# Second half of the first layer's states, its normed rows and the frequency matrix issued inside the cell's steps, with a floor of idle matmuls per step

## What was changed

The stage ahead of the cell now makes states for the first 128 times of all eight sequences only, keeping the running sums. States of the second 128 times, the normed rows u and their bias, the frequency matrix and the next mixer's small exponentials are issued inside the cell's steps; the products that turn the second half's states into the cell's given sums move from steps 4 to 7 to steps 84 to 87. Between steps with real matmuls the order of TensorE has idle matmuls where it had none, and the scan products of the first half are pairs of tiles. In the last two layers the order strings differ, and transposes and row products are issued tile by tile. The diff, cut to its core:

```diff
         "tensor": (
-            "22201wwwwww2wwwwww222222wwwwww2wwwwww2wwwwww2wwwwww2wwwwww2wwwwww2wwwwww2wwwwww2wwwwww2wwwwww2wwwwww"
+            "22210wwwwww210wwwwww2wwwwww2wwwwww2w11w211ww2www0w2000wwww21ww21ww2w0w20ww2wwwwww2wwwwww2wwwwww2wwww"
...
-            "ww2wwwwww2wwwwww2wwwwww2wwwwww2wwwwww2wwwwww2wwww020002wwwwww2002111210w20121121www2wwwwww2wwwwww2ww"
-            "wwww2wwwwww2wwwwww2wwwwww2ww00200ww2ww0w20020www2w0wwwww2002111w210w21121120021002002002002002002002"
-            "0021121121121121121121121121121121021121121121121020020020020020020020020020020020020020020020020020"
-            "02002002002012102002012112112112112112112112112112112112112112000201w2000201w211210w2www121121www2ww"
...
+            "ww20ww21ww20ww20ww20ww20ww20ww20ww20ww20ww20ww20ww20ww20ww21ww21ww20ww20ww20ww20ww21ww20ww21ww21ww21"
+            "ww21ww21ww21ww21ww21ww21ww21ww21ww21ww21ww21ww21ww21ww21ww21ww21ww21ww21ww21ww21ww21ww21ww20ww20ww21"
...
+        self.u_scales = sb("l0_scales", STREAMS, TURNS, 5, GT)
+        self.sums_kept = sb("l0_sums_kept", B)
...
+def place(n, half):
+    return slice(2 * GT * n + half, 2 * GT * (n + 1), 2)
+def tile(n, half, j):
+    return 2 * (GT * n + j) + half
+def cols(j):
+    return slice(j * P, (j + 1) * P)
+def first_layer(nc, m, n, half, bufs, signals, fine=False):
+    stats, mv, xn, xnT, bd, cs, turn_bank, ball_bank = bufs
+    var_ready, rstd_ready, step, scale_ready, xn_ready, xnT_ps, xnT_ready, ball_ps, states_ready = signals
+    nrm = m.u_scales[:, n, half]
+    by_batch = lambda ap: ap.rearrange("p (b t) -> p b t", b=GT)
+    along = lambda table: table[:, half * P:(half + 1) * P].unsqueeze(1).broadcast_to([P, GT, P])
+    def gpsimd(pool):
+        yield from Stage(pool, var_ready, 1).wait()
+        nc.gpsimd.tensor_tensor(nrm[:, 2:4, :], nrm[:, 0:2, :], m.W("half_power").unsqueeze(1).broadcast_to([P, 2, GT]),
+                                ALU.pow).then_inc(rstd_ready, 1)
+    def scalar(act):
+        yield from Stage(act, xnT_ps, 1).wait()
+        nc.scalar.activation(xnT, turn_bank[:, :], ACT.Identity, scale=m.W("ng"), bias=m.W("nb")).then_inc(xnT_ready, 1)
+    def tensor(pe):
+        yield from Stage(pe, xn_ready, 1).wait()
+        for j in range(GT):
+            if fine and j:
+                yield
+            last = nc.tensor.transpose(turn_bank[:, cols(j)], xn[:, j, :], m.W("ident"))
+        last.then_inc(xnT_ps, 1)
+        yield from Stage(pe, xnT_ready, 1).wait()
+        nc.tensor.matmul(ball_bank[:, 0:2 * P], m.W("BwT"), xnT[:, 0:2 * P], start=True, stop=True)
+        if fine:
+            yield
+        nc.tensor.matmul(ball_bank[:, 2 * P:], m.W("BwT"), xnT[:, 2 * P:], start=False, stop=True, skip_group_check=True)\
+            .then_inc(ball_ps, 1)
+    def vector(dve):
+        v = nc.vector
+        s = Stage(dve, step, 4)
+        yield from mean_var(v, s, stats, mv, nrm[:, 0, :], lambda j: m.x[:, tile(n, half, j), :], fine)
+        v.tensor_scalar(nrm[:, 1, :], mv[:, :, 1], 1.0 + EPS, EPS * EPS, ALU.mult, ALU.add).then_inc(var_ready, 1)
+        yield from Stage(dve, rstd_ready, 1).wait()
+        for j in range(GT):
+            if fine and j:
+                yield
+            last = v.tensor_scalar(xn[:, j, :], m.x[:, tile(n, half, j), :], mv[:, j, 0:1], nrm[:, 3, j:j + 1],
+                                   ALU.subtract, ALU.mult)
+        last.then_inc(xn_ready, 1)
+        v.scalar_tensor_tensor(out=nrm[:, 4, :], in0=mv[:, :, 0], scalar=-1.0, in1=nrm[:, 2, :], op0=ALU.mult,
+                               op1=ALU.mult).then_inc(scale_ready, 1)
+        yield from Stage(dve, ball_ps, 1).wait()
+        yield from s.step(v.scalar_tensor_tensor(out=by_batch(bd), in0=by_batch(ball_bank[:, :]), scalar=m.W("Bb"),
+                                                 in1=along(m.ainv), op0=ALU.add, op1=ALU.mult))
+        for j in range(GT):
+            if fine and j:
+                yield
+            b = GT * n + j
+            last = v.tensor_tensor_scan(cs[:, cols(j)], m.W("ones")[:, 0:1].broadcast_to([P, P]), bd[:, cols(j)],
+                                        m.sums_kept[:, b:b + 1] if half else 0.0, ALU.mult, ALU.add)
+        yield from s.step(last)
+        v.tensor_tensor(m.states[:, :].rearrange("p (t b) -> p b t", b=B)[:, GT * n:GT * (n + 1), half * P:(half + 1) * P],
+                        by_batch(cs), along(m.apow), ALU.mult).then_inc(states_ready, 1)
+        if half == 0:
+            v.tensor_copy(m.sums_kept[:, GT * n:GT * (n + 1)], by_batch(cs)[:, :, P - 1]).then_inc(states_ready, 1)
+        s.end()
+    return dict(gpsimd=gpsimd, scalar=scalar, tensor=tensor, vector=vector)
...
+FIRST_LAYER = ["var_ready", "rstd_ready", "step", "scale_ready", "xn_ready", "xnT_ps", "xnT_ready", "ball_ps", "states_ready"]
...
+            bufs = (sb("bn", GT, 6), sb("mv", GT, 2), sb("xn", GT, D), sb("xnT", GC)[:, :], sb("b", GC)[:, :],
+                    sb("cs", GC)[:, :], *banks)
+            streams.append(first_layer(nc, m, n, 0, bufs, sems(nc, ctx, *[f"l0_{x}{n}" for x in FIRST_LAYER])))
...
-                by_turns(lambda n: part(turn, n))
+            by_turns(lambda n: streams[n]["gpsimd"](pool))
...
-            A(m.bias_rows[:, 0, :], into_bank[:, 2 * P + 2:3 * P + 2], ACT.Copy)
-            A(m.bias_rows[:, 1, :], dft_banks[2][:, P:2 * P], ACT.Copy)
...
+            A(m.bias_rows[:, :, :].rearrange("p k d -> p (k d)"), bias_bank[:, 0:2 * P], ACT.Copy)
+            by_turns(lambda n: streams[n]["scalar"](act))
...
     CHUNKS, SPAN = S // BT, 512 // B
     WARM_N = 272
+    DFT, AHEAD = 16, 84
...
         def ahead(k, g):
             if k >= 2:
+                for ready in half_states:
+                    pe.wait_ge(ready, 1)
                 pe.wait_ge(given_ready, 2 * (k - 2) + g + 1)
             nc.tensor.matmul(bulk[2 * (k % 2) + g][:, :], m.into[:, g, :], m.states[:, k * 512:(k + 1) * 512],
                              start=True, stop=True).then_inc(bulk_ps, 1)
+        cos, sin = m.W("dft_cos"), m.W("dft_sin")
+        transform = {DFT: (negated, 0, m.W("wr"), cos, None), DFT + 1: (None, 0, m.W("wi"), sin, None),
+                     DFT + 2: (None, 1, m.W("wr"), sin, None), DFT + 3: (None, 1, dft[:, 0, :], cos, halves),
+                     DFT + 8: (halves_copied, 2, dft[:, 1, :], cos, None), DFT + 9: (None, 2, dft[:, 2, :], sin, freq_sum)}
         ahead(0, 0)
         ahead(0, 1)
         yield
...
             nc.tensor.matmul(bank[:, c:c + B], m.ffH[:, :], h, start=False, stop=True, skip_group_check=True)
             nc.tensor.matmul(bank[:, c + B:c + 2 * B], m.gateH[:, :], h, start=False, stop=True,
                              skip_group_check=True).then_inc(sums_ready, 1)
-            if 4 <= t < 8:
-                ahead(2 + (t - 4) // 2, t % 2)
+            if AHEAD <= t < AHEAD + 4:
+                ahead(2 + (t - AHEAD) // 2, t % 2)
+            elif t in transform:
+                wait, out, lhsT, rhs, signal = transform[t]
+                if wait is not None:
+                    pe.wait_ge(wait, 1)
+                ins = nc.tensor.matmul(dft_bank[:, cols(out)], lhsT, rhs, start=(t == DFT), stop=True, skip_group_check=True)
+                if signal is not None:
+                    ins.then_inc(signal, 1)
     def gpsimd(pool, turn):
         if turn:
...
         t.memset(still[:, :], 0.0).then_inc(still_ready, 1)
         t.memset(m.moe[:, :, :], 0.0).then_inc(zeros_ready, 1)
         s = Stage(pool, fold_step, 0)
+        yield
+        pool.wait_ge(abar_ready, 1)
+        pool.wait_ge(a1_inv_ready, 1)
...
             if t < 2:
                 take(1, t)
-            elif 6 <= t < 10:
-                take(2 + (t - 6) // 2, t % 2)
+            elif AHEAD + 2 <= t < AHEAD + 6:
+                take(2 + (t - AHEAD - 2) // 2, t % 2)
+            elif t == 4:
+                act.wait_ge(m.late, 32)
+                A(m.a1[:, :], m.W("A1"), ACT.Exp).then_inc(a1_ready, 1)
+            elif t == 5:
+                A(col[:, 0:1], m.W("dt1"), ACT.Exp).then_inc(dt_step, 1)
+            elif t == 6:
+                act.wait_ge(dt_step, 1)
+                A(col[:, 1:2], col[:, 0:1], ACT.Copy, scale=-1.0).then_inc(dt_step, 1)
+            elif t == 7:
+                act.wait_ge(dt_step, 2)
+                A(m.abar1[:, :], m.a1[:, :], ACT.Exp, scale=col[:, 1:2]).then_inc(abar_ready, 1)
+            elif t == 8:
+                act.wait_ge(bound_ready, 1)
+                A(m.expA3[:, :], bounded[:, :], ACT.Exp).then_inc(exp_ready, 1)
+            elif t == 9:
+                A(dft[:, 0, :], m.W("wi"), ACT.Copy, scale=-1.0).then_inc(negated, 1)
+            elif t == DFT + 5:
+                act.wait_ge(halves, 1)
+                A(dft[:, 1:3, :].rearrange("p k d -> p (k d)"), dft_bank[:, 0:2 * P], ACT.Copy).then_inc(halves_copied, 1)
+            elif t == DFT + 11:
+                act.wait_ge(freq_sum, 1)
```

(116 more changed lines are left out.)

190 lines of the change are left out of this document (71 added, 119 removed).

## What the kernel has to compute

```python
# x: B=8 sequences, S=256 times, D=128
u = layernorm(x)
xn = layernorm(u) * norm_g + norm_b
A_pow = sigmoid(A_log) ** arange(S)[:, None]
states = A_pow * cumsum((xn @ B_w.T + B_b) / maximum(A_pow, 1e-8), axis=time)
ssm_out = states @ C_w.T + C_b
def step(h, xt):                                  # 256 times, one after another
    cat = concatenate([xt, h])
    ff1, ff2 = tanh(cat @ ff1_w.T + ff1_b), tanh(cat @ ff2_w.T + ff2_b)
    t_i = sigmoid((cat @ ta_w.T + ta_b) * 0.1 + (cat @ tb_w.T + tb_b))
    return ff1 * (1 - t_i) + t_i * ff2
cell = scan(step, 0, ssm_out)
x = x + layernorm(u + cell @ out_w.T + out_b)
x = x + layernorm(real(ifft(fft(layernorm(x)) @ w_freq)) + bias)
# then: a diagonal state-space mixer, an expert layer, and two more layers
```

## Where the time went without the edit

| what | value |
|---|---|
| median of 3 runs | 1078.05 us (1077.35 to 1086.32) |
| the profiled execution | 1079.61 us, span 1077.8 us |
| mean granted TensorE clock | 0.803 of full speed |
| busy: PE, VectorE, ScalarE, GpSimd | 786.3, 571.3, 292.5, 173.9 us |
| idle matmuls | 946, 140.4 us of PE, 283 ns each |
| tanh and step operation of the cell | 256 each, 184 and 168 ns |

### Its profile

One profiled execution on the slowest core, in us unless ns is written; L12 is line 12 of the kernel. 1 busy time (PEld: TensorE's weight loads), 2 busy tenths in 40 slices (PEclk: granted clock), 3 DMA queues, 4 the chain that ended last, 5 costly groups with the idle time before them and its releaser, 6 DMA issues. The chain is left out here.

```text
span 1077.8 us, 12135 instructions
## 1 busy us (share of the span) xinstructions
PE 786.3 (73%) x4317; PEld 579.1 (54%) x4318; DVE 571.3 (53%) x2088; ACT 292.5 (27%) x825; POOL 173.9 (16%) x191
## 2 busy tenths in 40 slices
PE   3399999999999477214377086586599967989773
PEld 2168888888888322212255044444467544676532
DVE  3512222469654699676022355655504686665786
ACT  3231311243222300100122063173132344423440
POOL 3110000120000300101657301201210211212110
PEclk9989999999987689556689586596577886869865
DMA  6030000000000000230122300000000000000000
GB/s 240 0 101 1 2 1 2 2 1 1 2 1 12 11 0 1 61 135 8 43 19 24 84 0 1 1 1 0 1 0 1 1 1 0 1 20 0 1 1 19
DMA packets 20878, 21.55 MB, mean 20 GB/s; under 512 B 1481, under 2 KB 17385, under 8 KB 20561
## 3 DMA queue, kind: packets, MB, share of 16 engines
q1 hardware_dynamic: 17106, 18.17, 5.0%
q0 software_dynamic: 3712, 2.61, 1.8%
HBM read 14.65 MB, written 6.12 MB: 19 GB/s over the span
## 5 line engine op out<-in xcount | busy, mean ns | idle before, releaser
L538 PE MATMUL warm_bank<-warm_operand 128*128 128x272 bf16 x946 | 140.4, 283 | 0.0
L638 DVE SCALAR_TENSOR_TENSOR cell_outputs<-cell_tanh 128x8 f32<-128x8 f32 x256 | 42.9, 168 | 159.3 <-ACT cell_tanh L612 157.1
L538 PEld LDWEIGHTS warm_bank<-warm_operand 128*128 128x128 bf16 x946 | 95.5, 112 | 12.7
L612 ACT ACTIVATE cell_tanh<-cell_bank 128x16 f32<-128x16 f32 x256 | 47.1, 184 | 201.9 <-PE cell_bank L576 198.6
L576 PE MATMUL cell_bank<-cell_outputs,gate_rec 128*128 128x8 f32 x510 | 95.8, 260 | 0.0
L575 PEld LDWEIGHTS cell_bank<-cell_outputs,ff_rec 128*128 128x128 f32 x510 | 78.8, 193 | 25.2 <-DVE cell_outputs L638 5.2
L575 PE MATMUL cell_bank<-cell_outputs,ff_rec 128*128 128x8 f32 x510 | 88.3, 245 | 1.1 <-DVE cell_outputs L638 0.7
L695 POOL TENSOR_TENSOR mid_scales<-mid_scales,full_params 128x4 f32<-128x4 f32 x24 | 24.1, 1010 | 352.6 <-DVE mid_scales L358 352.6
L576 PEld LDWEIGHTS cell_bank<-cell_outputs,gate_rec 128*128 128x128 f32 x510 | 79.9, 198 | 0.0
L695 POOL TENSOR_TENSOR l_scales<-l_scales,full_params 128x4 f32<-128x4 f32 x36 | 37.5, 1043 | 216.9 <-DVE l_scales L358 216.8
L761 PE MATMUL l_bank<-full_params,l_xn 128*128 128x128 f32 x64 | 15.2, 384 | 66.9 <-ACT l_xn L745 66.9
(11 more groups left out here) (422 smaller groups left out, 1584.4 us busy)
## 6 DMA issues: line engine op xcount, KB each, us to landing
work_then_expert_weights<-in_W_dram SPq DMA_DIRECT2D x2, 2048.0 KB, 10.9
full_params<-in_full_params_dram SPq DMA_DIRECT2D x1, 3299.0 KB, 16.7
expert_sums<-moe_sum SPq DMA_DIRECT2D x2, 1024.0 KB, 5.4
spread_params<-in_spread_params_dram SPq DMA_DIRECT2D x1, 1156.0 KB, 15.4
token_rows<-routed_rows SPq DMA_DIRECT2D x4, 272.0 KB, 2.4
moe_sum<-expert_sums SPq DMA_DIRECT2D x4, 256.0 KB, 4.4
_normed_then_moe_sum_odd<-expert_sums SPq DMA_DIRECT2D x4, 256.0 KB, 4.6
out_dram<-residual SPq DMA_DIRECT2D x4, 256.0 KB, 2.3
```

What stands on the lines that cost most here:

```text
L538: nc.tensor.matmul(warm[:, 0:WARM_N], still[:, 0:P], still[:, 0:WARM_N], start=True, stop=True)
L612: A(act_out[:, t % 2, :], banks[t // BT % 2][:, c:c + 2 * B], ACT.Tanh).then_inc(tanh_ready, 1)
L638: v.scalar_tensor_tensor(out=m.mixed[:, t * B:(t + 1) * B], in0=act_out[:, t % 2, B:2 * B], scalar=1.0, in1=act_out[:, t % 2, 0:B], op0=AL ...
```

## On the chip

Change in run time: -3.8%.

The changed kernel takes 1039.9 us (median of 10 runs, 1032.3 to 1043.1); the kernel before took 1083.4 us (median of 10 runs, 1072.8 to 1138.5). The ratio is 0.962, with a 95% interval of 0.958 to 0.966; it leaves out executions over 1.5% above the fastest of their kernel, which only the kernel before has here, so it is not the quotient of the two medians. The profiled execution took 1041.7 us, its span is 1039.9 us and the mean granted clock 0.818. Idle matmuls went from 946 to 1119.

A forecast was written before the change was run, and what follows sets the result against it. Serial chains were taken to bound the kernel: the first layer ahead of the cell, 256 round-trip steps, then the second half's tail and later layers. Sum: 1078 - 25 + 4 - 5 = 1052 us, 1036 to 1066 in 8 of 10 cases.

The forecast's parts named there:

- the main step: Ahead of the cell: serial first-layer work leaves the path to the first step, which should start some 25 us earlier.
- The cell should start some 25 us earlier: Start to the cell's first step: second turn, normed rows and frequency matrix leave this place, some 25 us less.
- both terms: Ahead of the cell: 23.3 us from last states product to frequency matrix move into steps; without normed rows about 2 more go.
- I allow 4 us: Cell steps: moved VectorE and ScalarE operations mostly fit gaps of about 0.9 us; 4 us added for those that don't.
- I expect 5 us of it back: Late cell steps: the clock falls to 0.72 and 0.50, 7 us lost; least work per step returns 5 us.
- the forecast's two terms: Cell steps: 4 us added for moved operations that don't fit, 5 us taken off for the clock kept up late.
- The finer yields and reorderings of the last layers I count as zero: Last layers: finer yields and reorderings change the time by zero.
- The tail after the cell stays: Second half's tail after the cell: its time does not change.

## Looking back

### Why the prediction was right, and where a size was wrong

The kernel became 3.8% faster (ratio 0.962; medians 1039.9 us and 1083.4). The forecast was 1052 us, 26 less than the 1078 known then, with 1036 to 1066 as the range: the main step was right, and the gain was larger than forecast, about 41 us by the ratio. The main cause is serial work taken from ahead of a chain of 256 steps: the first layer's second half of time, its normed rows and the frequency matrix no longer stand before the first step. The first step's result came at 36.5 us instead of 61.5, 25.0 of the 37.9 us between the two profiled spans, and the steps that took the work in did not get longer by it (255 of them in 284.4 us instead of 288.7). With the second half's states alone put back ahead of the cell the kernel took 1057.0 us, 17.1 more, and its steps were no shorter (284.6 us against 284.4). The other 8 us of the 25, from the normed rows and the frequency matrix, are read from the traces and were not undone on their own.

- "The cell should start some 25 us earlier": 25.0 measured, and both terms as predicted. The copy of the transposed rows starts at 20.0 us instead of 22.0, and everything between the first states product and the frequency matrix, 23.3 us, is gone from that place.
- "I allow 4 us" for moved operations that don't fit the gaps: too much. The first 18 steps, which hold all of the second half's states, took 20.0 us, 1.11 each against 1.09 in a plain stretch, about 0.4 us in all; six steps with the frequency matrix's products took 1.13 each, some 0.2 us more. The longest moved operation, 1.09 us on VectorE, lay in a step of 1.08 us. (The forecast works out the plain step as 18 steps per 20 us, which is 1.11; the 1.09 it uses is what the trace of before shows from one step to the next, so no term changes.)
- "I expect 5 us of it back": near the end of the cell of before the clock fell to half, which the forecast read as 7 us lost, and a least work in every step was to give 5 us back. The sign held, and the steps took 4.3 us less in all, where the forecast's two terms together give 1. But the sum treated the idle matmuls as a small extra, and in the changed kernel they are a condition of the whole gain. Without the 253 of them that stand beside real products in the later steps, the changed kernel took 1103.0 us, 63.1 more: the granted clock was near 0.50 from 196 to 376 us and a step took 1.71 us instead of 1.11. All 253 left at once, so which of them are needed is open. In the kernel before, the fall was short, some 17 us near 315 to 332; with added idle matmuls, five in the router's steps there, the one trace shows no fall. The cell then took 286.7 us, only 2 less, since the added work lengthens steps at full clock too (7 to 9 steps in 10 us), and the kernel took 0.996 of its time (0.992 to 1.000).
- "The finer yields and reorderings of the last layers I count as zero" is the step that failed. The last layer took 295.4 us instead of 306.1 in the two profiles. Put back alone, the old order of the last two layers cost the changed kernel 4.7 us (1044.6 us); alone in the kernel before, the new order gave 0.995 of its time (0.989 to 1.000). Neither is far from noise, but the traces point the same way: the last layer took 295.8 to 306.1 us in four traces with the old order, at granted clocks of 0.76 to 0.79, and 295.4 to 296.8 in four with the new, at 0.81. So some 5 us are most likely the order's, and the rest of the 10.7 fits the last layer's own scatter in the old order. The forecast gave no reason for putting the term at nothing.
- "The tail after the cell stays": 104.3 us after, 102.8 before.

The terms as measured give 25 us ahead of the cell, about 4 in its steps and about 5 in the last layers, 34 in all. The ratio 0.962 of 1083.4 us is 41 us, with 37 to 45 in its interval. What is left, some 3 to 11 us, is not settled. About 2 us are only that the profiled execution of the changed kernel (1041.7 us) was slower than its median. One trace speaks for the cell of before: with only the last layers changed, the same cell code had a second fall of the clock at 201 to 221 us and took 294.1 us instead of the 288.7 of the profiled execution, and no trace of the changed kernel with its floor shows a fall. How often the cell of before has that was not measured. Its executions do scatter with the clock: of those beside the experiments one took 1069.6 us at a mean granted clock of 0.814 and another 1087.9 at 0.784, while the changed kernel's twelve took 1032.3 to 1043.1 at 0.818 to 0.831. In which stage that clock is lost, their times alone do not show.

### What to carry to other kernels

A chain of short round trips, with engines waiting for each other in every step, is a place for other serial work: here 25 us of it went into gaps of 0.9 us for less than 1 us, since the moved pieces were no longer than a step; the longest step among those that took them in lasted 1.25 us against 1.09. When TensorE's work in such a chain is replaced or thinned, look at the granted clock by stretch, and see that every step keeps enough work: the changed kernel without its idle matmuls beside real products had one long stretch at the lower level, which cost more (63.1 us) than all that the change had won. A reordering that is meant as a by-product still belongs in the sum, if only as a range from the scatter of that stage.

### What the runs showed of the hardware

A TensorE that the profile shows as busy can stay at the lower clock. Without its idle matmuls beside real products, from 196 to 376 us, the changed kernel shows PE busy for nearly the whole stretch, at a mean clock of 0.52; between 230 and 340 us of it, where the steps hold the cell's products and mostly a pair of tiles and no idle matmul at all, the clock was 0.50 (one stretch of that run; span, busy time and count of PE, PEld, DVE, ACT, POOL, granted clock, DMA share, GB/s):

```profile
196.00:376.00 180.00, 178.23 (x720) 153.94 (x719) 81.24 (x360) 34.01 (x159) 8.97 (x12) 0.52 0.00 1
```

In the kernel before, a stretch with the same scan products cut in two halves, in steps without idle matmuls, kept 1.00 (columns as above):

```profile
250.00:300.00 50.00, 49.76 (x367) 44.17 (x366) 37.62 (x145) 12.59 (x69) 0.00 (x0) 1.00 0.01 1
```

So the busy share of a stretch (99.0% and 99.5%) does not tell its level, the less so as the same products take longer at the lower one (1.20 us for a pair instead of 0.68). Whether the pairs themselves or the level at which the stretch was entered makes the difference was not tried. The Trainium skill, page "TensorE: Matmul & The Clock Gate", section "What's actually happening", says that "the default state is throttled, and activity releases the throttle" and that there are two levels; the stretches here agree with the two levels, 1.00 and 0.50, that is 2.4 and 1.2 GHz.

ScalarE switched between tanh and exp inside the steps without a visible cost: at 40.74 us a tanh of 0.18 us, at 40.83 an exp of 0.21, at 41.83 the next tanh, 1.09 us after the one before, with no table load between them; elsewhere in this trace such a load takes 1283 ns. The Trainium skill, page "ScalarE: Activation LUTs", section "Table sets: the hidden batching unit", lists exp and tanh in one set, and the trace agrees.
